# A written-out order of attention steps, with four exponential buffers and the first half's queries first

## The edit

1. The list of steps is no longer sorted from computed times: it is read from a string, a letter for each step (`m` max, `s` score, `w` weigh, ...), one string for each attention.
2. The jobs of the first attention run in another order: all small jobs, then all big ones. Before it was one small, four big, three small.
3. The exponentials have a ring of four buffers instead of three. In the first attention the fourth lies in a space that holds expert weights later.
4. Where several heads' maxima share a bank (128 or 256 keys in reach), one matmul with all these heads' keys replaces one for each head.
5. `top` reads the rounded queries back through one identity matmul instead of two selection matmuls, and that one is issued ahead of the wait for the maxima.
6. The last two jobs of the first attention (before: three) take the way of `sums`, `spread`, `pack`, and the four filler matmuls of `sums` remain for the last job alone. The loads for later stages are issued one for each `max` step from the second job on, not all at the first `out`. The semaphore of the denominators is split in two.

```diff
-def attention_steps(jobs, late):
-    timed, made, last = [], set(), len(jobs) - 1
...
-    return [s for _, s in sorted(timed, key=lambda x: x[0])]
-MAX_FROM, MAX_TO, TOP_AT, KEYS_AT, RECIPROCAL_AT, INVERSE_AT = -0.3, 0.7, 0.8, 0.0, 0.1, 2.6
-LAG = 2
+def attention_steps(jobs, late, plan):
...
+    ahead = {letter: iter(steps) for letter, steps in streams.items()}
+    steps = [next(ahead[letter]) for letter in plan.replace(" ", "")]
+    return steps
-RING, OUTPUTS = 3, 4
+RING, OUTPUTS = 4, 4
...
-    pr = [ph.sb(f"pr{i}", [P, HG, widest]) for i in range(RING)]
+    pr = [ph.sb(f"pr{i}", [P, HG, widest]) for i in range(RING - (spare is not None))]
+    if spare is not None:
+        pr.append(spare)
...
-                if kind == "out" and n == 0:
-                    for dst, src in ahead:
-                        sp.dma_start(dst, src).then_inc(s_ahead, 16)
+                if kind == "max" and n and loads:
+                    dst, src = loads.pop(0)
+                    sp.dma_start(dst, src).then_inc(s_ahead, 16)
...
-                    if kind == "top" and len(job.halves) == 2:
-                        pairs += 1
-                        pe.wait_ge(s_mx, pairs)
-                    elif kind == "top":
-                        for unit in range(max(0, len(job.maxima) - WORK), len(job.maxima)):
-                            banks.read(pe, work["max", n, unit])
-                    pe.matmul(w[:, 0:job.qw], hb.pick[:, 2, job.g], hb.hi[1][:, a], start=True, stop=False)
-                    last_pass = pe.matmul(w[:, 0:job.qw], hb.pick[:, 3, job.g], hb.lo[1][:, a], start=False,
-                                          stop=kind == "queries")
-                    if kind == "top":
+                    if kind == "queries":
+                        pe.matmul(w[:, 0:job.qw], hb.pick[:, 2, job.g], hb.hi[1][:, a], start=True, stop=False)
+                        last_pass = pe.matmul(w[:, 0:job.qw], hb.pick[:, 3, job.g], hb.lo[1][:, a], start=False,
+                                              stop=True)
+                    else:
+                        pe.matmul(w[:, 0:job.qw], K.identr[:], qp[:, job.g, a], start=True, stop=False)
+                        if len(job.halves) == 2:
+                            pairs += 1
+                            pe.wait_ge(s_mx, pairs)
+                        else:
+                            for unit in range(max(0, len(job.maxima) - WORK), len(job.maxima)):
+                                banks.read(pe, work["max", n, unit])
...
-                    for h in range(heads):
-                        q = job.q0 + P * c
-                        last = pe.matmul(w[:, keys * h:keys * h + keys], qp[:, job.g, q:q + P],
-                                         kpad[:, job.g, j + h, BANK * x:BANK * x + keys], start=True, stop=True)
-                    last.then_inc(banks.full[work[s][0]], 1)
+                    q = job.q0 + P * c
+                    pe.matmul(w[:, 0:heads * keys], qp[:, job.g, q:q + P],
+                              kpad[:, job.g, j:j + heads, BANK * x:BANK * x + keys], start=True, stop=True)\
+                      .then_inc(banks.full[work[s][0]], 1)
...
-                    K.fill(pe, 4, w)
+                    if n == last:
+                        K.fill(pe, 4, w)
...
-        attention_phase(nc, K, hb, "attn0", [Job(g, q0, qw, True) for q0, qw, g in CAUSAL_ORDER], HD ** -0.5, 3, small,
-                        clear=True)
+        attention_phase(nc, K, hb, "attn0", [Job(g, q0, qw, True) for q0, qw, g in CAUSAL_ORDER], HD ** -0.5, 2, PLAN0, small,
+                        clear=True, spare=ex0.w2[:].rearrange("p (h e) c d -> p h (e c d)", h=HG))
...
-        attention_phase(nc, K, hb, "attn1", [Job(g, 0, OWN, False) for g in range(G)], (HD // 2) ** -0.5, 2,
+        attention_phase(nc, K, hb, "attn1", [Job(g, 0, OWN, False) for g in range(G)], (HD // 2) ** -0.5, 2, PLAN1,
                         ex0.loads(t, 0))
...
-CAUSAL_ORDER = [(0, BANK, 0)] + [(BANK, BANK, g) for g in range(G)] + [(0, BANK, g) for g in range(1, G)]
+CAUSAL_ORDER = [(q0, BANK, g) for q0 in (0, BANK) for g in range(G)]
+PLAN0 = ("kkkmkmkmkmmmmkmmkmmkmkmtmkmsmsmmsmskmsssmmmwsmsmtsmmssmsmmmssmwsmsmsmsmtwwmosmsmsmmrmwwmmsmsmsmwwosmimsmssmt"
+         "msmsmmsmwmmkmsmsmsmmsmswwwsmssmmomsmssmmwwrwmtmsmmsmsmsksmssmmmsksmsmwsmsmsimorssmmsmmwwwmsmsmsmmsmsmsmswwsi"
+         "smtsrmmsmsmsmmwwwosmsmmsmskmsssmmmsmswsmssimmsswmmssmsmmsmsmsmrwwwmssmmtmsmsmssmsmmsmssmwwwsmsmsmsmsmsmsoism"
+         "smswwsmsmmsmsmsmsmsmswwssstsswssswssswrwossswssswssslsswssswssslsissswlwwwolll")
+PLAN1 = ("kkkkmmkmmkmmmkmmmmkmmkmmkmmmtkmsmssmmmsmsmwwmmsssmmmswwsmsmsmsmsmsmstwwwwkmsmsmsmsmsomsmsmswwwwsmsmsmsmsmmsm"
+         "rsstwwwwomsmssmmsmsmmssmwwwmsmssmmsismswsstswwssswworssswsislsswwssswlwssswwlwolll")
```

More of the change, by code:

```diff
@@ L358, in diagonal @@
         return self.causal and BANK * x + self.keys(c, x) == self.q0 + P * c + P
-def attention_steps(jobs, late):
-    timed, made, last = [], set(), len(jobs) - 1
[L365 to L381, removed]
-    for n, job in enumerate(jobs):
[L383 to L396, removed]
-    return [s for _, s in sorted(timed, key=lambda x: x[0])]
@@ L400 @@
-MAX_FROM, MAX_TO, TOP_AT, KEYS_AT, RECIPROCAL_AT, INVERSE_AT = -0.3, 0.7, 0.8, 0.0, 0.1, 2.6
-LAG = 2
+def attention_steps(jobs, late, plan):
+    made, keys, last = set(), [], len(jobs) - 1
+    for n, job in enumerate(jobs):
+        keys += [("keys", job.g, x) for x in job.halves if (job.g, x) not in made] + [("queries", n, 0)]
+        made |= {(job.g, x) for x in job.halves}
+    spread, packed = range(last + 1 - late), range(last + 1 - late, last + 1)
+    streams = {
+        "k": keys,
+        "m": [("max", n, i) for n, job in enumerate(jobs) for i in range(len(job.maxima))],
+        "t": [("top", n, 0) for n in range(last + 1)],
+        "s": [("score", n, i) for n, job in enumerate(jobs) for i in range(len(job.tiles))],
+        "w": [("weigh", n, c) for n, job in enumerate(jobs) for c in job.chunks],
+        "o": [("out", n, 0) for n in range(last + 1)],
+        "r": [("reciprocal", n, 0) for n in spread],
+        "i": [("inverse", n, 0) for n in spread],
+        "l": [(kind, n, 0) for n in packed for kind in ("sums", "spread", "pack")],
+    }
+    ahead = {letter: iter(steps) for letter, steps in streams.items()}
+    steps = [next(ahead[letter]) for letter in plan.replace(" ", "")]
+    assert len(steps) == sum(len(x) for x in streams.values())
+    return steps
@@ L402, with attention_phase @@
 WORK_STEPS = ("max", "top", "keys", "queries", "inverse", "sums", "spread", "pack")
 WORK, TILES = 4, 3
-RING, OUTPUTS = 3, 4
-def attention_phase(nc, K, hb, tag, jobs, scale, late, ahead=(), clear=False):
+RING, OUTPUTS = 4, 4
+def attention_phase(nc, K, hb, tag, jobs, scale, late, plan, ahead=(), clear=False, spare=None):
     ph = Phase(nc, tag)
@@ L428, in attention_phase @@
     s_st, s_p, s_pv, s_oe = (ph.sem(x) for x in ("scores", "exp_done", "weighed", "outputs_read"))
-    s_dn, s_rd, s_rr, s_ct = (ph.sem(x) for x in (
-        "denominators_spread", "reciprocals", "reciprocals_back", "context"))
+    s_dn = [ph.sem(f"denominators_spread{i}") for i in range(2)]
+    s_rd, s_rr, s_ct = (ph.sem(x) for x in ("reciprocals", "reciprocals_back", "context"))
     s_ctc = [ph.sem(f"context_packed{i}") for i in range(2)]
     s_ahead = ph.sem("ahead")
-    steps, last = attention_steps(jobs, late), len(jobs) - 1
+    steps, last = attention_steps(jobs, late, plan), len(jobs) - 1
     work = {s: banks.place(n) for n, s in enumerate(s for s in steps if s[0] in WORK_STEPS)}
@@ L454, in _ @@
         def _(sp):
+            loads = list(ahead)
             for kind, n, i in steps:
@@ L469, in _ @@
                     sp.dma_start(dn[:, n % 2, 0:qw // 32],
-                                 oe[n % OUTPUTS][ONE::32, 0:qw].rearrange("j (a f) -> j a f", a=32)).then_inc(s_dn, 16)
+                                 oe[n % OUTPUTS][ONE::32, 0:qw].rearrange("j (a f) -> j a f", a=32))\
+                      .then_inc(s_dn[n % 2], 16)
                 if kind == "reciprocal":
@@ L619, in _ @@
                     f = jobs[n].qw // 32
-                    dve.wait_ge(s_dn, 16 * (n + 1))
+                    dve.wait_ge(s_dn[n % 2], 16 * (n // 2 + 1))
                     dve.reciprocal(rd[:, 0:f], dn[:, n % 2, 0:f]).then_inc(s_step, 1)
```

## The computation

```
x  [2, 1024, 128]
x = layernorm(x + attention(x))      # 16 heads of 8, causal, softmax over 1024 keys
x = layernorm(x + mixture0(x))       # holds an attention without mask (16 heads, 4 wide), then 8 experts, top 2
x = layernorm(x + attention2(x))     # 16 heads of 64, causal within 256 rows
x = layernorm(x + mixture1(x))       # 14 experts, top 2, clip to +-100

# the part that the change touches, for each head:
scores = where(causal, q @ k.T, -inf)            # first attention; without the mask in the second
attn   = softmax(scores / sqrt(width), axis=-1)  # exp(s - rowmax) / sum
ctx    = attn @ v
```

## Where the time went without the edit

| | before |
|---|---|
| median of 3 runs | 470.8 us (470.08, 470.8, 480.93) |
| span of the profiled execution, slowest core (its own device time is not listed apart) | 469.2 us |
| spans of the eight cores | 464.7 to 469.2 us |
| mean granted TensorE clock, by core | 0.951 to 0.963 |
| busy: TensorE matmul / weight load | 410.8 us (88%) / 252.5 us (54%) |
| busy: VectorE / ScalarE / GpSimd | 282.2 / 244.3 / 92.2 us |

### Its profile

One profiled execution on the slowest core, in us unless ns is written; L12 is line 12 of the kernel. 1 busy time (PEld: TensorE's weight loads), 2 busy tenths in 40 slices (PEclk: granted clock), 3 DMA queues, 4 the chain that ended last, 5 costly groups with the idle time before them and its releaser, 6 DMA issues. The chain is left out here.

```text
span 469.2 us, 7516 instructions; the slowest of 8 cores (464.7 to 469.2 us)
## 1 busy us (share of the span) xinstructions
PE 410.8 (88%) x2555; PEld 252.5 (54%) x2555; DVE 282.2 (60%) x736; ACT 244.3 (52%) x473; POOL 92.2 (20%) x136
## 2 busy tenths in 40 slices
PE   4879999999999998677899996978899889997992
PEld 2446556555545554344666563855564455544892
DVE  2379986869536611538777701645678978572533
ACT  1336475757677662533566773547384342324453
POOL 5181001121212421200000001304001475310000
PEclk9999999999999999998899999889799998999797
DMA  5101030100000000001116100972525000000000
GB/s 138 48 23 46 18 72 11 38 7 3 8 3 7 8 7 1 0 1 40 44 26 168 51 5 0 281 221 46 134 46 134 1 2 0 2 0 2 0 1 11
DMA packets 25721, 19.45 MB, mean 41 GB/s; under 512 B 11380, under 2 KB 22452, under 8 KB 25300
## 3 DMA queue, kind: packets, MB, share of 16 engines
q1 hardware_dynamic: 25252, 17.81, 14.9%
q0 software_dynamic: 432, 1.18, 0.8%
HBM read 11.75 MB, written 1.18 MB: 28 GB/s over the span
## 5 line engine op out<-in xcount | busy, mean ns | idle before, releaser
L551 ACT ACTIVATE attn_pr<-psum 128x512 f32<-128x512 f32 (+1 forms) x216 | 112.6, 587 | 50.0 <-PE psum L682 49.8
L610 DVE TENSOR_REDUCE attn_mx<-psum 128x1 f32<-128x512 f32 x128 | 82.7, 685 | 18.2 <-PE psum L670 17.7
L670 PE MATMUL psum<-kpad,qp 128*128 128x512 f32 (+3 forms) x256 | 87.6, 397 | 6.4 <-ACT qp L541 2.2
L682 PE MATMUL psum<-qp,kpad 128*128 128x256 f32 (+3 forms) x320 | 79.8, 336 | 1.8 <-ACT attn_pr L551 1.3
L606 DVE CUSTOM_DVE_ANT_0 psum<-psum,maskq_sb 128x128 f32<-128x128 f32 (+3 forms) x128 | 59.2, 520 | 28.1 <-PE psum L670 27.9
L670 PEld LDWEIGHTS psum<-kpad,qp 128*128 128x128 f32 x256 | 44.4, 192 | 47.0 <-issue 30.2
L682 PEld LDWEIGHTS psum<-qp,kpad 128*128 128x128 f32 x320 | 52.8, 190 | 23.9 <-ACT attn_pr L551 14.1
L695 PE MATMUL psum<-attn_pr,v 128*32 128x256 f32 (+3 forms) x640 | 61.3, 455 | 0.4 <-POOL attn_pr L508 0.2
L130 PE MATMUL psum<-maskq_sb 128*128 128x512 bf16 (+1 forms) x124 | 32.7, 417 | 6.0 <-PEq L67 3.9
L508 POOL TENSOR_SCALAR_AFFINE_SELECT attn_pr<-attn_pr 128x512 f32<-128x512 f32 x32 | 20.3, 634 | 81.4 <-ACT attn_pr L551 81.4
L1289 ACT ACTIVATE attn_p<-psum 128x512 f32<-128x512 f32 (+3 forms) x40 | 17.8, 468 | 31.0 <-PE psum L1405 30.9
(11 more groups left out here) (186 smaller groups left out, 635.6 us busy)
## 6 DMA issues: line engine op xcount, KB each, us to landing
ex_w<-in_w SPq DMA_DIRECT2D x44, 128.0 KB, 3.1
kpad<-attn_kc SPq DMA_DIRECT2D x52, 64.0 KB, 2.0
pick<-in_pick POOLq DMA_DIRECT2D x1, 1024.0 KB
attn_qa<-attn_qa SPq DMA_DIRECT2D x2, 512.0 KB, 4.2
attn_kb<-attn_ka SPq DMA_DIRECT2D x2, 512.0 KB, 4.6
attn_values<-attn_vs SPq DMA_DIRECT2D x2, 512.0 KB, 3.8
ex_w<-attn_values SPq DMA_DIRECT2D x2, 512.0 KB
ex_w<-in_x SPq DMA_DIRECT2D x2, 256.0 KB, 3.9
```

The lines of the kernel that those rows point to most:

```text
L551: act.activation(pr[chunk_no[n, c] % RING][:, j:j + heads, a:a + w], tiles[at % TILES][:, 0:heads * w].rearrange("p (j q) -> p j q", q=w), ...
L610: last_read = dve.reduce_max(dst, w[:, 0:heads * keys].rearrange("p (j k) -> p j k", j=heads), AX.X, negate=True)
L670: last = pe.matmul(w[:, keys * h:keys * h + keys], qp[:, job.g, q:q + P], kpad[:, job.g, j + h, BANK * x:BANK * x + keys], start=True, sto ...
L682: last = pe.matmul(tiles[at % TILES][:, job.at(c, h)], kpad[:, job.g, j + h, P * c:P * c + P], qp[:, job.g, job.q0 + a:job.q0 + job.qw], s ...
```

## Forecast, written ahead of the run

It took TensorE to bound the first attention's middle and the second attention, VectorE the start. TensorE's work (5 to 6 us) with order and buffer summed to about 10 us, giving 461 us, 8 times in 10 between 451 and 471.

## On the chip

The kernel now needs 7.7% less time.

The changed kernel takes 436.8 us (median of five runs) beside 473.4 us for the kernel before on the same chips. The ratio is 0.9229, with a 95% interval from 0.9172 to 0.9285, or 36.5 us less. In two of its five runs one die had a lower clock; the ratio leaves such runs out.

What follows compares the result with a forecast made beforehand.

Steps and rivals of the forecast that it cites:

- TensorE sets the pace in the middle of the first attention: Middle of the first attention: TensorE busy 41.8 of 42 us, VectorE 33.1, ScalarE 29.5, so TensorE sets the pace.
- TensorE's own work: Both attentions: fewer matmuls save TensorE 7 us, of which 5 to 6 count, as its work lies on the path in part.
- the joined maxima: Narrow maxima in 8 jobs: joining them removes 40 of 192 matmuls, about 0.15 us each, counted as 3 us.
- the shorter `top`: The 12 `top` steps: one selection matmul fewer in each gives TensorE another 4 us.
- The order of jobs: First attention: evenly spread maxima end some 10 us sooner, but a big job is left for the tail; 3 us from both.
- The fourth buffer: Ring of exponentials: ScalarE's idle time nearly all ends on score matmuls, so it frees only TensorE's order, 1 us.
- The second attention, bound by TensorE: Second attention: TensorE busy 20 of 20 us and the bound; 3 us of the forecast gain falls here.
- The rival: Twelve jobs: fixed order holds TensorE at late steps, 0.5 us once or twice each, longer tail; 475 us, no separate chance.

## Review

### Why the prediction was wrong

The forecast was 461 us, between 451 and 471, and the time was 436.8: the direction was right and the size was short by more than three times, 10 us for 36.5.

**The step that failed: that TensorE sets the pace in the middle of the first attention, read from its busy 41.8 of 42 us.** With it the gain was sought in TensorE's work (5 to 6 us), and the order got 3 us. The busy time hides waits, because a matmul's record reaches past the start of the next: 512-wide matmuls start every 0.23 us and are recorded with 0.39. With the change TensorE shows the same busy time (41.6 of 42 us) while VectorE gets 5.5 us more done in the same stretch. VectorE was the one to look at: before the change it had 105.5 us of work in the 140 us to its last maximum and idled 34.5 us, nearly all of it ended by the query-major score matmuls of its `max` steps. The prediction had quoted 28.1 us of that idle time and, without a reason for the size, took 10 us as what the order could win back; with the change the last maximum came 32.9 us sooner.

**The main cause of the measured gain is the written order of the steps.** With the changed kernel's steps sorted by computed times as before, and all else of the change kept, it took 467.5 us; the written order is worth 31 of the 36.5 us. VectorE's last maximum of the first attention comes at 132.4 instead of 165.3 us. Two things in it must meet: where `max` and `score` steps stand against each other (they nearly alternate), and where the `weigh` steps stand, which hold TensorE for up to 2.7 us at a time in the first attention. The first without the second (weighs evenly, two chunks behind) brought 8.6 us, the second without the first 1.8 us, both 30.7. Regular groups of weighs (460.0 us) or weighs one chunk later (457.5 us) did no better than even ones (459.4 us), so it is neither the grouping nor the slack but where each stands. In the traces the written order puts long stretches of weighs where VectorE has filled banks to work off: from 50 to 130 us VectorE waited 0.2 us of the 21.3 us that weighs held TensorE, with regular groups 8.3 of 19.2 us. That this is what makes the places good is read from the traces; no run moved a single group.

**TensorE's own work, 3 us for the joined maxima and 4 us for the shorter `top`, of which 5 to 6 were to count: too much.** With the two edits alone the kernel took 475.1 us against 473.3, nothing gained, in part at a lower granted clock (0.88 to 0.93 from the norm ahead of the second attention to the norm behind the first experts, beside 0.93 to 0.94). Under the written order, where engines wait less, taking them back cost about 3 us (439.7 against 436.8).

**The order of jobs, VectorE done some 10 us sooner and a longer tail, 3 us net with the steps' order: right kinds, wrong sizes.** The maxima ended 32.9 us sooner. The tail did grow, by 5 us on the cores with the full clock and by 7.4 on the slowest core, whose granted clock fell to 0.87 in it; a big job is now last. The order of the jobs alone was worth 7 us (474.6 to 467.5 us, both with sorted steps).

**The fourth buffer, 1 us: right for it alone and missing its part.** With weighs two chunks behind, three and four buffers took the same (457.9 and 459.4 us). But the written order leaves up to four chunks open and can't run with three.

**The second attention, bound by TensorE and good for 3 us: it gave 10.2** from the norm ahead of it to the norm behind the first experts, 121.7 to 111.5 us. TensorE showed 20 of 20 us busy in its middle both before and after, with 170 and then 184 matmuls. The cause is again the written order: with the changed kernel's steps sorted the stretch took 122.6 us, and with the written order but even weighs 121.0.

**The rival, that a fixed order holds TensorE at late steps and ends at 475 us,** did not come true. A regular group of weighs did idle VectorE 2.10 us at once; in the changed kernel VectorE's longest wait for the matmuls of a `max` step, from 28 to 134 us, was 0.9 us.

### What to carry to other kernels

Where several engines walk one list and hand work over through a few banks, add up each engine's work to its last step of a stage and compare it with the time to that step. Here VectorE idled a quarter of it, and that showed what a better order could bring, though TensorE looked 99% busy. Try the long blocks of one engine where its consumers have the most work queued, and don't judge the parts of such an order one by one: here the halves brought 8.6 and 1.8 us and the whole 30.7. Edits that shorten an engine's work are worth measuring again after the order is mended: these went from nothing to about 3 us.

### What the runs showed of the hardware

Matmuls of 512 columns in this rounded 32-bit type follow each other at 0.23 us at the full clock, though each is recorded with 0.39. From TensorE's timeline after the change, three starts of a run from 100.91 to 101.60 us:

```profile
100.68 0.39 PE L659 MATMUL psum<-kpad,qp 128*128 128x512 f32 x1
100.91 0.85 PE L671 MATMUL psum<-qp,kpad 128*128 128x512 f32 x3
101.60 0.86 PE L659 MATMUL psum<-kpad,qp 128*128 128x512 f32 x3
```

The Trainium skill, page "TensorE: Matmul & The Clock Gate", section "Back-to-back issue gap", gives about 216 ns (518 cycles at 2.4 GHz) for 512 columns as the gap of an isolated matmul, and about 131 ns for a stream of weight loads and matmuls. This is such a stream, with a weight load of 0.19 us beside each matmul, and its 0.23 us agree with the first figure within 0.02 us and not with the second; here the measurement decides.

A full-width weigh by itself holds TensorE for 1.00 us (103.22 to the next weight load at 104.22 us, with even weighs), one in a group of three for 0.90 (2.71 us for three, in the changed kernel). Regular groups of weighs didn't turn this small saving into time (460.0 us against 459.4 with lone ones).
